# Routing steps over attention at other places of the macro, with the big tile's product and the next keys' units moved

**Trace summary.** The page is one execution under the profiler, slowest core; times in us unless marked ns, Lnnn a source line. Parts: engine busy times, 40 slices in busy tenths (PEclk is TensorE's granted clock), DMA queues, the critical chain, the costliest instruction groups (busy, mean ns, idle before and its releaser), DMA issues. The chain is left out here.

```text
span 2119.5 us, 34272 instructions
## 1 busy us (share of the span) xinstructions
PE 1886.7 (89%) x11782; PEld 1568.5 (74%) x11782; DVE 1357.2 (64%) x3198; ACT 1153.3 (54%) x2632; POOL 1302.9 (61%) x1057
## 2 busy tenths in 40 slices
PE   5999999998999999999999999999999999776720
PEld 4888888887888888877888888877888888543310
DVE  5666666676667667666666767756666777652228
ACT  3657565655566655565665656555655555322313
POOL 5758584858566666666484757576666655215843
PEclk8999999999999999999999999999999999895655
DMA  4003000001100100000200100011001000487364
GB/s 176 12 26 101 7 20 6 21 6 51 56 21 6 41 6 26 6 31 21 66 11 11 36 6 26 6 51 35 21 6 41 16 1 26 161 327 229 58 190 148
DMA packets 74233, 111.77 MB, mean 53 GB/s; under 512 B 10790, under 2 KB 54772, under 8 KB 72928
## 3 DMA queue, kind: packets, MB, share of 16 engines
q1 hardware_dynamic: 61040, 88.42, 12.5%
q0 software_dynamic: 8544, 12.73, 2.6%
q10 hardware_dynamic: 4480, 8.44, 1.2%
HBM read 81.90 MB, written 35.47 MB: 55 GB/s over the span
## 5 line engine op out<-in xcount | busy, mean ns | idle before, releaser
L563 PE MATMUL s_ps<-kT,q 128*128 128x512 f32 (+3 forms) x2304 | 598.5, 378 | 16.8 <-ACT probs L960 8.3
L826 DVE TENSOR_TENSOR pT<-t_ps,pT 128x512 fp32r<-128x512 f32 (+3 forms) x768 | 401.6, 551 | 329.1 <-ACT pT L971 328.1
L563 PEld LDWEIGHTS s_ps<-kT,q 128*128 128x128 f32 x2304 | 409.2, 195 | 61.8 <-ACT probs L960 14.2
L588 PE MATMUL av_ps<-pT,v 128*128 128x512 f32 x1728 | 437.3, 399 | 0.0
L813 DVE TENSOR_REDUCE neg_max<-s_ps 128x1 f32<-128x640 f32 (+7 forms) x512 | 384.1, 750 | 70.5 <-PE s_ps L563 64.7
L1122 POOL TENSOR_TENSOR k_roped<-raw,sinT 64x512 f32<-64x512 f32 x316 | 406.6, 1287 | 24.3
L960 ACT ACTIVATE probs<-s_ps,neg_max 128x640 f32<-128x640 f32 (+7 forms) x512 | 381.2, 745 | 68.4 <-DVE neg_max L813 66.9
L971 ACT ACTIVATE pT<-t_ps 128x512 fp32r<-128x512 f32 (+3 forms) x768 | 348.2, 489 | 128.0 <-PE t_ps L573 122.4
L1119 POOL TENSOR_TENSOR k_roped<-raw,cosT 128x512 f32<-128x512 f32 x158 | 204.0, 1291 | 278.8 <-ACT raw L932 259.9
L588 PEld LDWEIGHTS av_ps<-pT,v 128*128 128x128 f32 x1728 | 316.0, 190 | 59.8
L573 PE MATMUL t_ps<-k_ident,probs 128*128 128x128 f32 x2304 | 341.5, 275 | 14.7 <-DVE pT L826 10.4
(11 more groups left out here) (234 smaller groups left out, 1882.0 us busy)
## 6 DMA issues: line engine op xcount, KB each, us to landing
w_early<-in_expert_w SPq DMA_DIRECT2D x5, 2560.0 KB, 26.7
k_staged<-in_wpack SPq DMA_DIRECT2D x47, 256.0 KB, 2.8
k_staged<-in_wpack SPq DMA_DIRECT2D x16, 512.0 KB, 3.7
w_early<-sums SPq DMA_DIRECT2D x16, 512.0 KB, 8.5
e_w_late<-in_expert_w SPq DMA_DIRECT2D x3, 2560.0 KB, 21.4
sums<-sums ACTq DMA_DIRECT2D x1, 4144.0 KB, 15.7
k_xw<-in_x SPq DMA_DIRECT2D x4, 1024.0 KB, 5.6
k_xb<-in_x SPq DMA_DIRECT2D x4, 1024.0 KB, 5.2
```

The costliest lines, as they stand in the source:

```text
L563: last = pe.matmul(out, q[:, macro % 2, a, h, int(big)], kT[:, g % 2, s, lo:hi], start=(n == 0), stop=(n == 2))
L588: last = pe.matmul(av_ps[:], v[:, g % 2, a, j], pT[:, s, part_slot(p) + j], start=(j == 0 and n == 0), stop=(j == blocks - 1 and n == 2))
L826: dve.tensor_tensor(lo, t_ps[n % 2][:, 0:count * P].rearrange("p (j n) -> p j n", n=P), hi.bitcast(F32), ALU.subtract).then_inc(t_lo, 1)
```

**Timings so far.**

- time, median of 3 (lowest to highest): 2110.24 us (2109.83 to 2123.09)
- the profiled execution's own time, and its span: 2121.3 us, 2119.5 us
- TensorE busy: 1886.7 us (89%)
- VectorE busy: 1357.2 us (64%)
- ScalarE busy: 1153.3 us (54%)
- GpSimd busy: 1302.9 us (61%)
- DMA: 111.77 MB, mean 53 GB/s

**Computes.**

```python
def reference(x, ...):
    x = x + _layernorm(attention(_layernorm(x), Wq, Wk, Wv, Wo))       # 16 heads, 4 kv heads, head size 128, RoPE, causal
    x = x + _layernorm(moe(_layernorm(x), gate_w, bias, w_gate, ...))
    return x

def moe(x, ...):                                    # 64 experts, 6 chosen per token out of 4 of 8 groups
    topk_w, topk_ids = _grouped_topk(x @ gate_w, bias)
    y = _routed_moe(x, topk_w, topk_ids, w_gate, w_up, w_down)   # at most CAP = 48 tokens per expert, the first ones
    shared = silu(x @ ws_gate) * (x @ ws_up) @ ws_down
    return y + shared
```

**Patch.** It writes the steps of the half batches as three tables in place of computed ones, with other numbers: within them the norms' x2 transposes, the logits, the selection and the keys come at other steps. `av_0` (first part of the big tile's attention product) goes from ahead of the transposes of place 6 to behind those of place 5, `next_kv` from behind to ahead of the transposes of place 6, `next_x` from place 7 to behind place 6. The next x's statistics, its scaling and the passes of selection also get other steps. No instruction is added or removed.

```diff
--- before.py
+++ after.py
@@ -76,8 +76,8 @@
     return 0 if p % 2 == 0 else part_blocks(p - 1)
 
 
-BEFORE = {0: ('out_0',), 1: ('out_1', 'av_small'), 2: ('q_0',), 3: ('q_1',), 5: ('out_3',), 6: ('av_0',), 7: ('next_x',)}
-AFTER = {3: ('out_2',), 6: ('av_1', 'next_kv')}
+BEFORE = {0: ('out_0',), 1: ('out_1', 'av_small'), 2: ('q_0',), 3: ('q_1',), 5: ('out_3',), 6: ('next_kv',)}
+AFTER = {3: ('out_2',), 5: ('av_0',), 6: ('av_1', 'next_x')}
 
 
 def side_units(table, s):
@@ -103,19 +103,17 @@
     return out
 
 
+QUAD_STEPS = (
+    dict(y=(-8, -7, -6), y_rstd=(-3,), y_add=(0, 1), x1=(4, 5, 6), x1_rstd=(9,), x1_apply=(11, 12), x2=(13, 14), logit=(44,), biased=(46,), groups=(48, 49, 50, 51, 52, 53), mask=(55,), top=(56, 57), chosen=(61,), key=(62,), total=(62,), weight=(62,)),
+    dict(y=(12, 13, 14), y_rstd=(14,), y_add=(16, 17), x1=(21, 22, 23), x1_rstd=(24,), x1_apply=(25, 26), x2=(30, 31), logit=(68,), biased=(70,), groups=(73, 74, 75, 76, 77, 78), mask=(78,), top=(87, 88), chosen=(90,), key=(93,), total=(90,), weight=(95,)),
+    dict(y=(-11, -11, -10), y_rstd=(-9,), y_add=(-8, -8), x1=(-7, -7, -6), x1_rstd=(-4,), x1_apply=(-4, -4), x2=(-3, -2), logit=(-1,), biased=(0,), groups=(0, 0, 1, 1, 2, 2), mask=(3,), top=(4, 4), chosen=(5,), key=(6,), total=(6,), weight=(7,)),
+)
+
+
 def quad_steps(n):
     b, i = divmod(n, 2)
-    if n == QUADS - 2:
-        norms = dict(y=(-11, -11, -10), y_rstd=(-9,), y_add=(-8, -8), x1=(-7, -7, -6), x1_rstd=(-5,), x1_apply=(-4, -4), x2=(-3, -2))
-        scores = dict(logit=(-1,), biased=(0,), groups=(0, 0, 1, 1, 2, 2), mask=(3,), top=(4, 4), chosen=(5,), key=(6,), total=(6,), weight=(7,))
-    else:
-        at = 17 if i else 0
-        norms = dict(y=(-10, -9, -8), y_rstd=(-6,), y_add=(-3, -2), x1=(-1, 0, 1), x1_rstd=(3,), x1_apply=(5, 6), x2=(8, 9))
-        norms = {name: [at + s for s in steps] for name, steps in norms.items()}
-        at = 68 if i else 46
-        scores = dict(logit=(0,), biased=(2,), groups=(4, 5, 6, 7, 8, 9), mask=(11,), top=(13, 14), chosen=(16,), key=(18,), total=(18,), weight=(20,))
-        scores = {name: [at + s for s in steps] for name, steps in scores.items()}
-    return {name: [BATCH_STEPS * (b + 1) + at for at in steps] for name, steps in [*norms.items(), *scores.items()]}
+    offsets = QUAD_STEPS[2 if n == QUADS - 2 else i]
+    return {name: [BATCH_STEPS * (b + 1) + at for at in steps] for name, steps in offsets.items()}
 
 
 LATE = {}
@@ -153,8 +151,8 @@
 V_AT = {u: n for n, u in enumerate([u for u in MISC_ORDER if u[0] == "v"])}
 
 FIRST_SCALED = 5
-X_STEPS = dict(x=(35, 36, 37, 38, 39), x_rstd=(41,), x_apply=(43, 44, 45, 46))
-PASS_STEPS = (92, 95, 98, 101, 104, 107)
+X_STEPS = dict(x=(33, 34, 35, 36, 37), x_rstd=(39,), x_apply=(45, 46, 47, 48))
+PASS_STEPS = (97, 100, 103, 106, 109, 112)
 
 
 def stages_by_step(names):
```

**Effect.** The edit saved 2.2% of the run time.

| | before | after |
|---|---|---|
| time, median of 4 (lowest to highest) | 2112.31 us (2109.83 to 2123.09) | 2068.08 us (2066.59 to 2069.20) |
| ratio, 95% interval | | 0.9778 (0.9758 to 0.9798) |
| the profiled execution's own time, and its span | 2121.3, 2119.5 us | 2069.0, 2067.2 us |

The change makes the kernel 44 us faster.

What follows compares the result with a forecast made beforehand. The prediction took TensorE's own work to bound attention. About 18 us of waits and 4 us of clock would go, 22 us together, with 6 us given back: predicted 2094 us, range 2079 to 2110.

Steps and rivals of the forecast that it cites:

- the 6 us given back for VectorE's work: VectorE, carrying the same steps elsewhere, would be late for other outputs and transposes, costing 6 us.
- the 4 us for the clock: TensorE's slower clock, held some 5 us after each of three x2 stalls: another 4 us to go, an estimate.
- cannot by itself gain much: In attention, moving the big tile's product and key/value unit gains little alone; TensorE is busy 119.39 of 120 us in batch 0.
- 20.1 us of waits: TensorE's waits from batch 1: x2 transposes 8.0, key transposes 4.5 and 3.5, q projection 4.1 us; about 18 would go.
- At places 5 to 7 of the eight steps of a macro: x2 at places 5, 6, 7 has the big product (some 3 us) or scores behind the unit before; supports the 18 us.
- The rival, that the reload of xw would hold VectorE: Next x's statistics at step 33: two 5.6 us reloads hold VectorE about 5 us each; with new waits, 2113 us; no separate chance.

**Why the time fell by twice what was forecast.**

The forecast was 2094 us, 18 us under the measured time of before (2112.31 us); the kernel takes 2068.08, 44 us under it, and below the range of 2079 to 2110. **The main cause:** TensorE bounds attention, and the old steps put routing and norm work in front of what it needs, from batch 1 on. The new ones take away 32.5 us of its idle time (67.9 to 35.4 us) and, with the stalls, nine stretches of 44 us in all at half clock, which cost about 20 us more of busy time. Together that is the 52.8 us by which attention is shorter in the two profiled executions. With only the step tables changed the kernel took 2081.29 us, 34 us under before; the moved units bring the rest, though they are worth nothing by themselves. Two terms of the forecast failed: the 6 us given back for VectorE's work, and the 4 us for the clock.

- **Moving the big tile's product and the key/value unit "cannot by itself gain much": right.** With only these moved, the kernel took 2119.48 us beside 2115.45 us for before. But they are not idle parts of the change: with the step tables in place they are worth another 13 us (2081.29 us without them, 2068.08 with them), since the attention product then lies between two users of the bank `misc_ps`: without it the x2 and key transposes at their new steps waited 20.3 us for the unit ahead. With the routing steps moved alone the kernel gained 2.5 us with an interval that holds zero, and the key transposes waited 4.5 and 3.2 us where they had waited 4.5 and 3.5. Who stands directly ahead in the bank's order decides, and that takes both tables.

- **20.1 us of waits at the x2 transposes, the keys and the q projection, of which about 18 go: right.** All four of these waits are gone, and 2.6 us of waiting for the copy of x2 turn up at other units.

- **6 us given back, since VectorE "carries the same steps, only elsewhere": this step failed.** TensorE's idle time outside those four waits did not grow by 6 us, it fell by 12.4 (32.5 less 20.1). Rows of waits that are new or grew did come, some 10 us in all (transposes for the exponentials 2.5 to 3.9 us, the attention product for VectorE 0 to 2.5, units behind the copy of x2 and others). But the waits that name no moved unit fell by more: the outputs' for VectorE from 14.1 to 5.1 us, the transposes' from 10.4 to 5.9, the scores' from 8.3 to 5.4. An in-order engine's work costs the busiest engine nothing where that one is not waiting for it, so moving the same work is not neutral.

- **The largest single piece was not in the sum.** The residual addition of the second half batch stood at steps 14 and 15, directly ahead of the maxima of a big tile's first rows; the scores waited 2.25 us, the next output 1.46 us, and 6.8 us at half clock followed, once a batch. The diff moves it two steps on, behind those maxima. With that alone moved the kernel took 2099.75 us in place of 2115.45, 16 us faster. Its trace is 18 us shorter than that of before over attention, and only 6 us of this is idle time, as the transposes then waited 8.6 us for the exponentials in place of 2.5, but no more than 0.9 us at a time; 12 us is clock, since 17.1 us in place of 44.3 stood at half clock, partly because two stalls that had not changed were not followed by it this time. In the waits of before the piece showed as "scores wait for the exponentials, 8.3 us", which names neither VectorE nor the addition: it has to be followed back from ScalarE to the maximum and to what VectorE did before it.

- **The clock was priced at 4 us and cost about 20 in the profiled execution: this term was mis-sized.** I took one stall, read 1.65 us for a block of 1.28, and took some 5 us of it behind each of the three x2 stalls. For those three the size was about right: 3.4 us at half clock each, 5 us lost. What was missing is the other six stretches: three at the key transposes' waits of 1.50 us for v, and the three of 6.8 us at the residual addition that I had not listed. With seven stalls of 4 us put into batch 0 of the changed kernel, a stretch at half clock came with each, and attention was 41.5 us longer: 27.3 us more idle time, 14.2 us more busy time. The Trainium skill, TensorE: Matmul & The Clock Gate, "HAM oscillation — how this bites in real kernels", prices throttled time at half its length; the traces agree (39.7 us of matmuls at half clock before, busy time down by 20.3 us). The part of the clock in the 44 us between the medians is not known as closely, for the profiled execution of before lies 9 us above its median.

- **At places 5 to 7 of the eight steps of a macro the x2 transposes have the big product or scores between them and the unit ahead: right, but only with the moved units.** With the new steps and the old units they waited 12.6 us, more than the 8.0 us of before. Put back to places 0 and 1 the first half's x2 waited again, 3.7 us for the output and 5.0 us behind its own copy, and the kernel took 2072.63 us, 4.6 us more; but each wait for the output was 1.2 us, not the 2.65 us of before, and none was followed by half clock. VectorE had more other work at the old steps (statistics of y, maxima over 896 columns in place of 768); that this is the difference was not isolated.

- **The rival, that the reload of xw would hold VectorE, did not come true.** In the trace of the changed kernel the load is issued at 576.8 us and takes 5.8 us; VectorE comes to the statistics at 584.8 us without a wait. It has some 2 us to spare.

What stays open: the norms of the first half batch, the x2 steps and the next x's steps, moved alone, were not run. They are what is left of the tables' 34 us when the 16 us of the residual addition and the 2.5 us of the routing are taken off, some 15 us, which assumes that the parts add, and the side units show that they need not.

**What to carry to other kernels.**

Before you price a rearrangement around a busy TensorE, list the stretches of reduced granted clock over the whole stage beside the waits: a stall is worth its length plus half of the stretch that comes with it, and several short waits can be cheaper than one long wait of the same sum. Waits that name another engine have to be followed back to the work that made that engine late. In a chain through one bank, move a unit and what stands ahead of it together; each alone only finds the next neighbour. Long work of an in-order engine belongs behind, not ahead of, the short reduction that the busiest engine's next product hangs on.

**What the runs showed of the hardware.**

A single stall of TensorE was enough to drop its clock from 2.4 to 1.2 GHz for 3.4 or 6.8 us. That came with all seven stalls of some 4 us (3.56 to 4.35), and in before with all three of 2.65 us and the three of 1.50 us behind the v projection. The stretch began between 1.6 us ahead of the stall's end and 1.1 us behind it. The same stall did not always do it: with the residual addition alone moved, x2 waited 2.66 us in batch 1 (to 497.96 us) and the clock stayed at full, and of the three waits of 1.50 us for v two had a stretch. With x2 put back to places 0 and 1, waits of 1.24 and 1.67 us 8 us apart left the clock at full in all three batches.

The same residual addition, 128 x 256 values from two SBUF tensors, took between 0.47 and 1.51 us on VectorE. Its group in before, and then in after (28 instructions; busy time, mean ns):

```profile
L724 DVE SCALAR_TENSOR_TENSOR k_xb<-k_xw,k_y_rstd,k_xb 128x256 f32<-128x256 f32 x28 | 26.7, 996 | 0.0
```

```profile
L722 DVE SCALAR_TENSOR_TENSOR k_xb<-k_xw,k_y_rstd,k_xb 128x256 f32<-128x256 f32 x28 | 17.8, 678 | 0.0
```

GpSimd's timeline of before, while two of them took 2.92 us from 522.75 us on, has no pause of 0.1 us:

```profile
522.69 1.28 POOL L1119 TENSOR_TENSOR k_roped<-raw,cosT 128x512 f32<-128x512 f32 x1
524.04 2.75 POOL L1122 TENSOR_TENSOR k_roped<-raw,sinT 64x512 f32<-64x512 f32 x2
```

In after the second pair took 0.87 us from 528.69 us on, most of it while GpSimd was idle (528.0 to 529.3 us). The Trainium skill, SBUF — State Buffer, "Who interferes with whom", says that a VectorE instruction with two SBUF inputs contends with a GpSimd instruction that reads SBUF. The pairs agree, and no run here isolates it. With the new steps these additions took 8.9 us less of VectorE's time; that they met GpSimd less often is the likely reason, not a shown one.
